# Sigmoids through tanh, record rows scaled by the router's sum, and new call orders in a fused two-layer kernel

## The diff under test

Three parts. The two sigmoids become 0.5 + 0.5 tanh(x/2); the one under the softmax over the sequence needs only exp(0.5 tanh(x/2)), as a constant factor cancels, so its clamp, addition and reciprocal go. The rows `R` are scaled by S, the router's sum of exponentials (the last layer norm takes the scale out, with its epsilon times S squared): the reciprocal of S and the separate gate column go, and the rows become one float shorter. The second pass computes the down products of a group into one bank and takes both halves in one product with the expert's scales and one addition. Last, all calls of the front on TensorE, ScalarE, VectorE and GpSimd stand in a new order, written out without the loop over pairs; the maps' order and the SiLU, exponential and tanh calls are part of it. The core:

```diff
-HREC, RREC = D + 1, D + 2
+HREC, RREC = D + 1, D + 1
 # ScalarE
         def gexp(b):
-            act.wait_ge(s["chw"], at("chw", b, 1))
-            act.activation(CHW[:], CHW[:], ACT.Exp, scale=-1.0).then_inc(s["gexp"], 1)
+            act.wait_ge(s["chw"], at("chw", b, 0))
+            act.activation(CHW[:], CHW[:], ACT.Tanh, scale=0.5).then_inc(s["gexp"], 1)
         def oexp(g):
-            act.activation(o_e[:], o_e[:], ACT.Exp, scale=-1.0).then_inc(s["oexp"], 1)
+            act.activation(o_e[:], o_e[:], ACT.Tanh, scale=0.5).then_inc(s["oexp"], 1)
         def oexp2(g):
-            act.wait_ge(s["ode"], NO * g + 24)
-            act.activation(o_e[:], o_e[:], ACT.Exp).then_inc(s["oexp2"], 1)
+            act.wait_ge(s["oexp"], g + 1)
+            act.activation(o_e[:], o_e[:], ACT.Exp, scale=0.5).then_inc(s["oexp2"], 1)
 # VectorE
         def chw(b, k):
...
-                ins = dve.tensor_scalar(CHW[:], CHW[:], -80.0, None, ALU.max)
-                ins = dve.tensor_scalar(CHW[:], CHW[:], 1.0, None, ALU.add)
-                ins = dve.reciprocal(CHW[:], CHW[:])
+                ins = dve.tensor_scalar(CHW[:], CHW[:], 0.5, 0.5, ALU.mult, ALU.add)
-        def rs3(b):
-            dve.tensor_tensor(R3[b % 2][:, 1], V3[b % 2][:, 1], R3[b % 2][:, 1], ALU.mult).then_inc(s["rs3"], 1)
         def router(b, k):
...
-                dve.tensor_reduce(r_mx[:], r_lg[:], AX.X, ALU.add).then_inc(s["rsum"], 1)
-                ins = dve.reciprocal(GATE[:, T], r_mx[:])
+                ins = dve.tensor_reduce(GATE[:, T], r_lg[:], AX.X, ALU.add)
         def y(b, j):
-                dve.wait_ge(s["rs3"], at("rs3", b))
-            dve.scalar_tensor_tensor(R[b % 2][:, j, 0:D], ..., R3[b % 2][:, 1, j:j + 1], e2s[:, NE, :], ALU.mult,
+                dve.wait_ge(s["rout"], at("rout", b, 6))
+            dve.scalar_tensor_tensor(R[b % 2][:, j, 0:D], ..., GATE[:, b * NT + j:b * NT + j + 1], e2s[:, NE, :], ALU.mult,
         def r(b, i):
-            dve.tensor_tensor(R[b % 2][:, o, 0:D], R[b % 2][:, o, 0:D], X2[b % NX2][:, o, :], ALU.add).then_inc(s["r"], 1)
+            for j in (2 * i, 2 * i + 1):
+                last = dve.scalar_tensor_tensor(R[b % 2][:, j, 0:D], X2[b % NX2][:, j, :], R3[b % 4][:, 1, j:j + 1], R[b % 2][:, j, 0:D], ALU.mult, ALU.add)
+            last.then_inc(s["r"], 1)
 # second pass
         def gdown(w, j):
-            if w >= 1:
-                pe.wait_ge(s["gy"], at("gy", w - 1, j))
+            if w >= 2 and j == 0:
+                pe.wait_ge(s["gy"], at("gy", w - 2))
-                last = pe.matmul(banks[j][:, 0:D], ...
+                last = pe.matmul(banks[w % 2][:, j * D:(j + 1) * D], ...
-        def gy(w, j):
-            dve.scalar_tensor_tensor(G_y[w % NGY][:, j, :], banks[j][:, 0:D], G_r[w % NGR][:, j, D:D + 1],
-                                     e2s[...], ALU.mult, ALU.mult).then_inc(s["gy"], 1)
+        def gy(w):
+                last = dve.tensor_tensor(G_y[w % NGY][:], sums, e2s[:, expert_of[w, 0], :].to_broadcast([P, NGT, D]), ALU.mult)
-        def gx(w, j):
-            dve.tensor_tensor(yj, yj, G_r[w % NGR][:, j, 0:D], ALU.add).then_inc(s["gx"], 1)
+        def gx(w):
+            dve.tensor_tensor(G_y[w % NGY][:], G_y[w % NGY][:], G_r[w % NGR][:, :, 0:D], ALU.add).then_inc(s["gx"], 1)
```

The order of the calls that use a table, on ScalarE, other calls left out (of a pair of batches before; of batches 0 and 1 of the fourth block after):

```diff
-        for g in range(2, 8):
-            gexp(2 * g - 2)
-            exp(2 * g, 0..3)
-            silu(2 * g - 4, 0..3)
-            rexp(2 * g - 4)
-            gexp(2 * g - 1)
-            silu(2 * g - 3, 0..3)
-            exp(2 * g + 1, 0..3)
-            rexp(2 * g - 3)
-            oexp(g - 1)
-            oexp2(g - 1)
+        exp(4, 0..3)
+        rexp(0)
+        silu(0, 0..3)
+        gexp(3)
+        silu(1, 0..3)
+        exp(5, 0..3)
+        rexp(1)
+        oexp(1)
+        oexp2(1)
+        gexp(4)
```

The end of the front on TensorE:

```diff
         logits(13)
         up(13, 0)
-        fuse(15)
         nb(7)
         rank(13)
         gn1(7)
         up(13, 1)
         gn2(7)
         up(13, 2)
         up(13, 3)
-        u(15, 0)
+        fuse(15)
         nb2(7)
-        u(15, 1)
-        osum(7)
         down(13, 0)
+        osum(7)
+        u(15, 0)
+        u(15, 1)
         down(13, 1)
...
         up(14, 0)
         rank(15)
-        up(14, 1)
-        counts()
-        up(14, 2)
-        up(14, 3)
+        for i in range(1, 4):
+            up(14, i)
+        counts()
         down(14, 0)
```

More of the change, by code:

```diff
@@ new lines, in act_program @@
+        for i in range(1, 4):
+            x2s(5, i)
+        Sh_(2, 3)
+        TTh_(5, 0)
+        x1c(6, 0)
+        hn(3, 0)
+        U_(4, 0)
+        x1c(6, 1)
+        map_s(3)
+        U_(4, 1)
+        hn(3, 1)
+        TTh_(5, 1)
+        hn(3, 2)
+        x1c(6, 2)
+        x1c(6, 3)
+        hn(3, 3)
+        gate_r(5)
+        qk(7)
+        HT_(3, 0)
+        gexp(5)
+        T1h_(6, 0)
+        HT_(3, 1)
+        map_r0(4)
+        T1h_(6, 1)
+        PS_(5)
+        sq2(6, 0)
+        silu(3, 0)
@@ new lines, in dve_program @@
+        T1l_(3, 0)
+        max_(4, 1)
+        qks(2, 2)
+        map1(2, 0)
+        max_(4, 2)
+        map1(2, 1)
+        map1(2, 2)
+        x3(1, 0)
+        max_(4, 3)
+        T1l_(3, 1)
+        map1(2, 3)
+        map1(2, 4)
+        x2(3, 0)
+        HTl_(0, 0)
+        HTl_(0, 1)
+        qks(2, 3)
+        x2(3, 1)
+        for i in range(6):
+            router(0, i)
+        rinv(4, 0)
+        Ml_(2)
+        ve0(3)
+        place(0, 0)
+        x1(4, 0)
+        x3(1, 1)
+        map0(2, 6)
@@ new lines, in dve_program @@
+        x3(1, 2)
+        place(0, 1)
+        bn0(4, 0)
+        rinv(4, 1)
+        mv_(4, 0)
+        ve1(3)
+        x3(1, 3)
+        rinv(4, 2)
+        x1(4, 1)
+        x1(4, 2)
+        bn0(4, 1)
+        Sl_(0, 0)
+        mv_(4, 1)
+        Sl_(0, 1)
+        rinv(4, 3)
+        x1(4, 3)
+        bn0(4, 2)
+        bn0(4, 3)
+        Sl_(0, 2)
+        Sl_(0, 3)
+        router(0, 6)
+        acc(0)
+        ve2(1)
+        rg(0)
+        place(0, 2)
+        TTl_(3, 0)
+        map0(3, 0)
@@ new lines, in dve_program @@
+        ode(1, 0)
+        router(1, 4)
+        ode(1, 1)
+        router(1, 5)
+        x2(4, 0)
+        ode(1, 2)
+        ode(1, 3)
+        place(1, 0)
+        ode(1, 4)
+        ode(1, 5)
+        max_(5, 2)
+        ode(1, 6)
+        ode(1, 7)
+        x2(4, 1)
+        map0(3, 3)
+        max_(5, 3)
+        ode(1, 8)
+        Sl_(1, 0)
+        ve1(4)
+        map0(3, 4)
+        ode(1, 9)
+        r(0, 0)
+        Ml_(3)
+        ode(1, 10)
+        ode(1, 11)
+        acc(1)
+        ode(1, 12)
@@ new lines, in dve_program @@
+        Sl_(1, 1)
+        ode(1, 13)
+        x2p(3)
+        for i in range(14, 20):
+            ode(1, i)
+        r(0, 1)
+        Sl_(1, 2)
+        rinv(5, 0)
+        TTl_(4, 0)
+        x1(5, 0)
+        bn0(5, 0)
+        rinv(5, 1)
+        ode(1, 20)
+        x1(5, 1)
+        ode(1, 21)
+        rinv(5, 2)
+        x1(5, 2)
+        router(1, 6)
+        bn0(5, 1)
+        place(1, 1)
+        ode(1, 22)
+        mv_(5, 0)
+        place(1, 2)
+        mv_(5, 1)
+        TTl_(4, 1)
@@ new lines, in dve_program @@
+        qks(4, 2)
+        y(1, 1)
+        map1(3, 1)
+        map1(3, 2)
+        max_(6, 1)
+        y(1, 2)
+        y(1, 3)
+        T1l_(5, 1)
+        max_(6, 2)
+        ve0(5)
+        max_(6, 3)
+        map1(3, 3)
+        x2(5, 0)
+        map1(3, 4)
+        HTl_(2, 0)
+        HTl_(2, 1)
+        x2(5, 1)
+        rg(1)
+        for i in range(4):
+            router(2, i)
+        qks(4, 3)
+        router(2, 4)
+        router(2, 5)
+        rinv(6, 0)
+        place(2, 0)
+        rinv(6, 1)
@@ new lines, in dve_program @@
+        x1(6, 0)
+        x1(6, 1)
+        ve1(5)
+        acc(2)
+        Sl_(2, 0)
+        Ml_(4)
+        rinv(6, 2)
+        Sl_(2, 1)
+        x3(3, 3)
+        x1(6, 2)
+        bn0(6, 0)
+        rinv(6, 3)
+        bn0(6, 1)
+        place(2, 1)
+        Sl_(2, 2)
+        ve2(3)
+        Sl_(2, 3)
+        r(1, 0)
+        mv_(6, 0)
+        bn0(6, 2)
+        r(1, 1)
+        router(2, 6)
+        mv_(6, 1)
+        TTl_(5, 0)
+        mv_(6, 2)
+        y(2, 0)
+        x1(6, 3)
+        bn0(6, 3)
@@ new lines, in dve_program @@
+        mv_(6, 3)
+        map0(3, 6)
+        y(2, 1)
+        TTl_(5, 1)
+        y(2, 2)
+        map0(4, 0)
+        y(2, 3)
+        rg(2)
+        qks(5, 0)
+        chw(5, 0)
+        map0(4, 1)
+        map0(4, 2)
+        qklo(7)
+        HTl_(3, 0)
+        T1l_(6, 0)
+        qks(5, 1)
+        qks(5, 2)
+        HTl_(3, 1)
+        chw(5, 1)
+        T1l_(6, 1)
+        qks(5, 3)
+        router(3, 0)
+        ode(2, 0)
+        max_(7, 0)
+        ode(2, 1)
+        ode(2, 2)
+        for i in range(1, 5):
+            router(3, i)
@@ new lines, in dve_program @@
+        ve0(6)
+        x2(6, 0)
+        ode(2, 3)
+        max_(7, 1)
+        ode(2, 4)
+        ode(2, 5)
+        max_(7, 2)
+        place(2, 2)
+        ode(2, 6)
```

(400 more changed lines are left out.)

3018 lines of the change are left out of this document (1948 added, 1070 removed).

## The program it belongs to

```python
x = layernorm(x + softmax(mask(q(x) k(x)^T / 4)) @ x)
x = layernorm(x + x @ ternary(w0).T)
# third block
A = A0 + conv(relu(groupnorm(conv(A0))))     # A0: a statistic of q and k, one per token
weights = softmax(sigmoid(A), axis=1)        # over the sequence
ch_w = sigmoid(relu(mean(x) @ ch_w1 + ch_b1) @ ch_w2 + ch_b2)
x = layernorm(x + (weights * v * ch_w) @ proj_w + proj_b)
# fourth block: 8 experts, one chosen per token
h = layernorm(x) * gamma + beta
probs = softmax(h @ router_w.T)
routed = expert[argmax(probs)](h) * max(probs)
x = layernorm(x + shared(h) + routed)        # experts: silu(h @ w1.T) @ w2.T, weights rounded
```

## Baseline

| what | value |
|---|---|
| time, median of 3 | 839.53 us |
| the profiled execution's span | 857.5 us |
| TensorE matmul busy | 757.0 us (88%) |
| VectorE busy | 701.9 us (82%) |
| ScalarE busy | 666.5 us (78%) |
| GpSimd busy | 348.6 us (41%) |
| mean granted TensorE clock | 0.949 |

### One profiled run, no edit

One profiled execution on the slowest core, in us unless ns is written; L12 is line 12 of the kernel. 1 busy time (PEld: TensorE's weight loads), 2 busy tenths in 40 slices (PEclk: granted clock), 3 DMA queues, 4 the chain that ended last, 5 costly groups with the idle time before them and its releaser, 6 DMA issues. The chain is left out here.

```text
span 857.5 us, 18637 instructions
## 1 busy us (share of the span) xinstructions
PE 757.0 (88%) x5485; PEld 599.5 (70%) x5485; DVE 701.9 (82%) x2133; ACT 666.5 (78%) x1459; POOL 348.6 (41%) x370
## 2 busy tenths in 40 slices
PE   2789999999999999999999999998575988988872
PEld 1468778778787777778778787886443876777761
DVE  4867887888888888888889887887657799999874
ACT  2457668878886987887789697785645899999993
POOL 2000020133533424233353332435544288887677
PEclk8769999999999999999999999999878999999996
DMA  7122210211312122130222220111114368655530
GB/s 252 25 79 70 74 51 26 81 44 56 123 51 76 56 99 81 51 111 26 75 82 87 81 75 26 56 37 58 50 56 124 118 172 224 196 171 162 150 112 26
DMA packets 50306, 76.58 MB, mean 89 GB/s; under 512 B 8541, under 2 KB 31007, under 8 KB 50208
## 3 DMA queue, kind: packets, MB, share of 16 engines
q1 hardware_dynamic: 39104, 48.47, 19.4%
q0 software_dynamic: 9600, 25.28, 8.2%
q10 hardware_dynamic: 1504, 1.64, 0.6%
HBM read 47.46 MB, written 28.95 MB: 89 GB/s over the span
## 5 line engine op out<-in xcount | busy, mean ns | idle before, releaser
L3473 POOL TENSOR_TENSOR R<-rstd,mhalf 128x4 f32<-128x4 f32 x16 | 20.0, 1249 | 286.9 <-DVE rstd L1962 286.9
L3643 POOL DMA_INDIRECT out<-G_y,Gid x72 | 78.6, 1092 | 27.1 <-ACT G_y L1921 11.4
L1905 ACT ACTIVATE G_S<-bank,e1b,e1s 128x256 f32<-128x256 f32 (+1 forms) x188 | 85.0, 542 | 1.2 <-PE bank L1286 1.1
L593 PE MATMUL bank<-X,PT 128*128 128x257 f32 x320 | 83.5, 398 | 1.9 <-DVE X L2006 1.7
L1298 PE MATMUL bank<-E2T,G_Sh 128*128 x288 | 66.6, 277 | 17.8 <-DVE G_Sl L3446 17.7
L1286 PE MATMUL bank<-G_T,E1T 128*128 128x256 f16 (+1 forms) x752 | 75.6, 250 | 7.5 <-issue 4.0
L3516 POOL DMA_INDIRECT rrec<-R,pos x64 | 68.0, 1062 | 32.9 <-issue 22.5
L3507 POOL DMA_INDIRECT hrec<-HN,pos x64 | 65.7, 1026 | 27.7 <-issue 15.9
L1286 PEld LDWEIGHTS bank<-G_T,E1T 128*128 x752 | 60.1, 99 | 18.1 <-issue 11.8
L813 PE MATMUL bank<-E2T,Sh 128*128 128x256 f16 x256 | 61.7, 285 | 7.0 <-DVE Sl L2146 6.7
L593 PEld LDWEIGHTS bank<-X,PT 128*128 128x128 f32 x320 | 58.6, 196 | 13.0 <-issue 4.5
(11 more groups left out here) (393 smaller groups left out, 2458.4 us busy)
## 6 DMA issues: line engine op xcount, KB each, us to landing
XT<-in_xT SPq DMA_DIRECT2D x16, 512.0 KB
X<-in_x SPq DMA_DIRECT2D x16, 512.0 KB, 5.7
G_r<-rrec SPq DMA_DIRECT2D x25, 258.0 KB
G_h<-hrec SPq DMA_DIRECT2D x25, 257.0 KB
e1n<-in_ew SPq DMA_DIRECT2D x8, 512.0 KB
e2n<-in_ew SPq DMA_DIRECT2D x8, 512.0 KB, 3.4
G_r<-rrec SPq DMA_DIRECT2D x22, 129.0 KB
G_h<-hrec SPq DMA_DIRECT2D x22, 128.5 KB
```

The source lines that it names most:

```text
L593: last = pe.matmul(bk[:, 0:D + 1], PT[b % 2][:, o:o + P], X[b % 2][:, k, :], start=k == 0, stop=k == i)
L1905: last = act.activation(G_S[w % NGS][:, ff, a:b], bk[:, o + a:o + b], ACT.Silu, bias=e1b[:, e, ff], scale=e1s[:, e, ff])
L3643: pool.indirect_dma_start(t["out"], bass.IndirectOffsetOnAxis(Gid[w % NGI][:, j:j + 1], 0), G_y[w % NGY][:, j, :], None, bounds_check=TOK ...
```

## Forecast, written ahead of the run

The prediction took TensorE to bound the front, chains of waits the drain and ScalarE the second pass. Gains of 3 us (front), 5 (drain), 2.5 (second pass) and 0.5 (start) summed to 11 us, giving 828.5 us, range 818 to 839.

## Timing with the edit

The kernel needs nearly the same time, 0.34% less.

The kernel after takes 836.27 us at the median, against 839.0 us before: a ratio of 0.9966 (95% interval 0.9956 to 0.9976), about 2.9 us. I had forecast 828.5 us, 818 to 839. The direction was right; the gain was a quarter of the forecast. One of the 20 timed runs of the kernel after took 1845.51 us and stands outside every comparison here; the others lie between 832.12 and 839.71 us.

A forecast was written before the change was run, and what follows sets the result against it.

The forecast's parts named there:

- Step one: Front, where TensorE is busy 117.95 of 120 us: the change was to gain 3 us there.
- Step two: Start of the kernel: a gain of 0.5 us, stated without further detail.
- Step three: Drain of the front into the second pass: 5 us from fewer table loads and the new order of its last calls.
- Step five: Second pass: merged products and additions save 15 us of VectorE, counted as 2.5 us because ScalarE is the bound.
- The other side: Whole kernel: loads stay near 32, new orders open gaps on TensorE, time 846 us; chance of slower 0.09.

## Afterwards

### Why the forecast of 828.5 us was wrong

**The new call order loses 5.7 us where TensorE is the bound and I had counted 3 us of gain, and the drain, where I had counted 5, gained nothing.** The change gains 6.4 us at the start and 4.1 in the second pass; the 5.7 us and 2.6 in the drain take most of that back. With the new arithmetic and the old call order the kernel took 833.35 us (0.9948 of before); with the new order, and 14 table loads fewer, 836.27 (0.9966). When the new order was kept for the first batches and the old one used from batch 6 on, it took 825.59 (0.9841). So about 13 us of gain are there to be had, and the kernel with the new order throughout is 10.5 us behind that.

The profiled executions say where. Five pairs of batches stand between ScalarE's copy of batch 5's row of maxima and that of batch 15, the last; the drain goes from there to the first group of the second pass, and the second pass to the end of the span. All in us, with the mean granted TensorE clock of the drain in brackets; it is 1.00 in the five pairs of every row:

| kernel | batch 5 at | five pairs | drain | second pass |
|---|---|---|---|---|
| before, second trace | 174.7 | 349.3 | 112.6 (0.92) | 200.9 |
| after | 168.3 | 355.0 | 115.2 (0.90) | 196.8 |
| after, 14 table loads put back | 168.2 | 358.8 | 117.5 (0.88) | 193.9 |
| after, second pass in halves again | 169.6 | 355.0 | 118.5 (0.86) | 198.4 |
| new arithmetic, old order | 172.4 | 349.9 | 114.2 (0.91) | 194.6 |
| the same, 12 table loads fewer | 173.5 | 348.0 | 114.2 (0.91) | 194.0 |
| new order, old one from batch 6 on | 165.9 | 350.3 | 112.7 (0.92) | 195.2 |
| new order, old one from batch 10 on | 166.1 | 356.2 | 116.7 (0.88) | 195.0 |
| new order, old one from batch 15 on | 166.1 | 357.8 | 115.1 (0.90) | 193.6 |

Of the 11.2 us between the spans of the kernel after and of the one with the old order from batch 6 on, 4.7 lie in the five pairs, and there they are the order's: the four rows with the old list there take 348.0 to 350.3 us, the others, with the new one for all or part of them, 355.0 or more, for matmuls of the same shapes. (The first trace of before, with the old list, took 360.2; it is the odd execution of 857.5 us and stands outside this comparison.) 2.4 lie ahead of batch 5, where the lists are the same: the clock rose to its upper level (2.4 GHz) at 34.5 us in one and at 28.3 us in the other. 2.5 lie in the drain and 1.6 in the second pass, and no run ties those to the order. The timed runs agree that the difference as a whole is real (824.84 to 826.61 us against 832.12 to 839.71).

**Step one, "3 us from the front": failed.** I read TensorE's 117.95 busy of 120 us as 2 us per 120 that a better order could fetch, and not what a worse one could add. That trace was a long execution (857.5 us). In a second one of 837.5 us a pair of batches took 69.80 us with TensorE busy for 69.80: nothing was left to win. A new order could only lose there, and it did: 355.0 us instead of 349.3. ScalarE wasn't the load on it (284.3 us busy against 298.8 with the old order from batch 6 on), so the likely reason is when its results come. The chain of waits in the kernel after shows one such place; TensorE's down products wait behind SiLUs and the splitting that follows them:

```profile
424.22 0.72 DVE Sl L2976
...
425.03 0.79 ACT S L1868
...
426.47 0.77 ACT S L1868
...
427.26 0.73 ACT Sh L1877
...
428.02 0.77 DVE Sl L2976
...
428.83 1.27 PE bank L812 x10
```

The first product of that call starts at 428.83 us, right after VectorE's last split ends. The matmul ahead of it started at 428.50, and matmuls of its kind follow one another every 0.12 us, so TensorE waited about 0.2 us there, and none of it is listed as idle, as the modelled end of that matmul covers it. That such waits make up all of the loss was not shown.

**Step two, "0.5 us from the start": too small.** The maxima of batch 5 were copied at 168.3 us instead of 174.7. Of these 6.4 us the old order with the new arithmetic has 2.3 (172.4 us). The first batches are where an order could gain, since TensorE waits there (31.19 of 40 us busy from 20 to 60 us in the second trace of before). With the earlier rise of the clock the same list reached 165.9.

**Step three, "5 us from the drain": failed; nothing was gained.** From the last batch's maxima to the first group it took 115.2 us instead of 112.6. I had put three saved loads on its chain and a gain for the new order on top. The loads went (4 lie in this stretch, 7 before), and the stretch got no shorter; with loads put back it took 117.5, at a lower clock. But the 2.6 us can't be laid to the order of the calls either. With the old order from batch 15 on, the drain took 115.1 us at a granted clock of 0.90, and in the new order 115.2 at 0.90. With the new order and the same code in the drain it took 115.2 at 0.90 in the kernel after, and 118.5 at 0.86 in the one with the second pass in halves again, and with the old order there from 112.6 at 0.92 to 116.7 at 0.88 (the odd first trace, 122.0 at 0.87, aside). So its length goes with the clock, and what the orders differ by at an equal clock is a microsecond at most. Whether the new order is what lowers the clock stays open.

In the old order 12 loads fewer brought 0.2 us by the medians and 1.2 by the ratios, which the noise covers. So the saved loads did little for the old order, and in the new one they paid part of what it costs.

**Step five, "2.5 us from the second pass": right in mechanism, and for the merging about in size.** Halves put back cost 2.3 us by the medians and 3.1 by the ratios. But the second pass as a whole gained more: it took 196.8 us instead of 200.9, and 193.6 to 195.2 in the six other traces with the same code. With the halves put back it still took 198.4. There the product no longer takes the gate, and a half takes 420 ns instead of 481; whether that is the rest of the gain was not measured. The product and the addition of 512 columns take 683 and 692 ns, as estimated; in 11 of the 36 groups, which have two experts, the product stays in halves, so VectorE saved about 13.6 us by these means and not 15. ScalarE is busy 40.00 of 40 us from 720 to 760 us, so a faster VectorE could not bring its 13.6 us in full.

**The sum.** By the two normal traces, 6.4 us at the start, minus 5.7 in the steady front, minus 2.6 in the drain, plus 4.1 in the second pass: 2.2 us, as 835.3 against 837.5 makes, where the timed runs give 2.9. The other side that I named, table loads near 32 and gaps in TensorE's work with 846 us, had one half right: TensorE lost time in the new order, and the loads did not stay. That VectorE's work in the front is about even held: 312.60 us busy in the five pairs, against 311.92.

### What to carry to other kernels

Where the bounding engine is busy for the whole of a period, a new call order has nothing to win and can lose. Price it as a risk and look for its gain in the fill and the drain. Before a bound is read from a trace, compare its span with the timed runs: a trace of 857.5 us for a kernel of 839 showed idle time that a normal execution didn't have. When a change mixes arithmetic with a new order, join the two orders at a batch where both have issued the same calls: one run then told that the first batches were worth keeping and that the rest cost time; joints at which the lists differed cost 2.8 and 3.8 us themselves. And before the difference of two stretches is laid to an order, look whether it begins where the orders begin to differ, and at the granted clock of both: 2.4 us here began ahead of that point, and the drain's length went with its clock.

### What I had not expected of the hardware

Busy time of TensorE can hold waits: it is 353.38 us for 2439 matmuls in one order and 348.57 us for 2440 in the other, both at a granted clock of 1.00, and in the place shown above a wait of about 0.2 us is part of it. The count of matmuls per stretch says more than the busy share.

The same calls can run at another level of the clock: 14 matmuls of 128x257 took 5.49 us in one kernel and 3.31 in another with the same list up to there, as the clock was at its lower level (1.2 GHz) until 34.5 us in one and at the upper (2.4 GHz) from 28.3 us on in the other. TensorE had done the same before: matmuls from 25.5 us on, then a wait of 1.5 us.

A table load of 1283 ns cost 0.26 us of the kernel's time in one order (3.7 us for 14) and no more than noise in another (0.2 us for 12, and 1.2 by the ratios). That its price is that of the slack around it is the reading that fits both.
